# A recommendation tower on one core: layer 2 with activations as weights, layer 3 on VectorE

**Trace summary.** How to read it: one execution, slowest core, us unless ns; L and a number is a source line. 1 busy time by engine, 2 the same in 40 slices (tenths; PEclk the granted TensorE clock), 3 DMA queues, 4 the chain that set the end, 5 groups by cost and what they waited for, 6 DMA issues and landing times.

```text
span 120.4 us, 2030 instructions
## 1 busy us (share of the span) xinstructions
PE 111.9 (93%) x750; PEld 80.7 (67%) x750; DVE 73.0 (61%) x187; ACT 52.6 (44%) x122; POOL 71.9 (60%) x82
## 2 busy tenths in 40 slices
PE   5859999999999999999988999998999996998993
PEld 2224445454545545459987999797998795998790
DVE  6079999999797979402575365823467402357520
ACT  4040225261808052448467264457363495354121
POOL 5777777677777877777767777677777500000000
DMA  2699385847375997221212212121221200000000
GB/s 38 201 408 384 119 282 98 299 105 269 118 255 143 294 282 155 59 50 44 65 46 64 50 44 65 44 65 48 52 59 44 65 8 0 0 0 0 5 0 1
DMA packets 7428, 13.03 MB, mean 108 GB/s; under 512 B 3071, under 2 KB 3583, under 8 KB 7418
## 3 DMA queue, kind: packets, MB, share of 16 engines
q1 hardware_dynamic: 5114, 8.18, 21.6%
q0 software_dynamic: 2304, 4.72, 15.0%
HBM read 12.89 MB, written 0.00 MB: 107 GB/s over the span
## 4 chain that ended last, share of the span: by engine, by line
PE 80%; ACT 6%; DVE 5%; DMA 5%; issue 1%; SPq 1%
PE acc L413 36%; PE dots L444 24%; PE acc L477 8%; PE turn L436 5%; DMA table<-in_tbl 5%; DVE gram L370 4%; ACT feat_t L267 3%; PE dots L502 3%; PE turn L502 2%; PE dots L453 1%; PE dots L513 1%; ACT feat_t L260 1%; ACT gram L276 1%; DVE pairs L386 1%; PE turn L513 1%
## 5 line engine op out<-in xcount | busy, mean ns | idle before, releaser
L242 POOL DMA_INDIRECT raw<-in_tbl,ids_all x72 | 70.4, 978 | 22.6 <-issue 21.6
L370 DVE COPY_PREDICATED gram<-second,dots 27x104 f32<-27x104 int32 x64 | 17.9, 279 | 20.4 <-ACT gram L276 19.8
L444 PE MATMUL dots<-feat_t 128*123 128x108 f32 x256 | 28.8, 273 | 0.9 <-ACT feat_t L267 0.7
L444 PEld LDWEIGHTS dots<-feat_t 128*123 128x123 f32 x256 | 28.1, 187 | 1.7 <-ACT feat_t L267 1.1
L340 DVE TENSOR_SCALAR onehot<-ids_half,row_no 128x512 bf16<-128x512 f16 x64 | 20.0, 383 | 6.1 <-ACT ids_half L256 6.1
L276 ACT COPY gram<-dots 27x112 f32<-27x112 f32 x64 | 15.6, 243 | 16.0 <-PE dots L444 14.8
L260 ACT COPY feat_t<-acc 128x512 f32<-128x512 f32 x8 | 8.5, 1066 | 28.8 <-PE acc L413 28.8
L267 ACT COPY feat_t<-turn 128x512 f32<-128x512 f32 (+1 forms) x20 | 18.8, 982 | 4.4 <-PE turn L436 4.3
L413 PE MATMUL acc<-onehot,table 128*128 128x512 bf16 x64 | 16.6, 406 | 1.7 <-DMA table<-in_tbl 1.7
L413 PE MATMUL acc<-onehot,low 128*128 128x512 bf16 x64 | 15.1, 379 | 0.0
L413 PE MATMUL acc<-onehot,rest 128*128 128x512 bf16 x64 | 15.1, 379 | 0.0
(11 more groups left out here) (41 smaller groups left out, 62.8 us busy)
## 6 DMA issues: line engine op xcount, KB each, us to landing
table<-in_tbl SPq DMA_DIRECT2D x8, 512.0 KB, 4.3
ids_row<-in_ids_t SPq DMA_DIRECT2D x8, 256.0 KB, 4.6
raw<-in_tbl,ids_all POOLq DMA_INDIRECT x72, 2.6
w_pairs<-in_w_pairs SPq DMA_DIRECT2D x1, 756.0 KB
w<-in_W_top SPq DMA_DIRECT2D x1, 512.0 KB
bottom_t<-in_r_t SPq DMA_DIRECT2D x1, 256.0 KB, 8.6
w_bottom<-in_w_bottom SPq DMA_DIRECT2D x1, 256.0 KB
ids_all<-in_ids SPq DMA_DIRECT2D x1, 52.0 KB, 2.2
```

The lines of the kernel that those rows point to most:

```text
L242: nc.gpsimd.indirect_dma_start(out=raw[:, t, f - 1, :], out_offset=None, in_=tables[i], in_offset=bass.IndirectOffsetOnAxis(ap=ids_all[:, ...
L370: last = nc.vector.copy_predicated(gram[own, u * UQ:(u + 1) * UQ, 0:HALF], second[own], dots[u % 2][own, :, s * NF + KC:(s + 1) * NF])
L444: last = nc.tensor.matmul(dots[u % 2][0:GP, i, 0:SG * NF], feat_t[:, t, q].rearrange("d s f -> d (s f)")[:, 0:GP], feat_t[:, t, q, :, 0:NF ...
```

**Starting point.**

| | before |
|---|---|
| time, median of 3 runs | 122.99 us (122.79 to 123.83) |
| the profiled execution, time | 122.18 us |
| the profiled execution, span | 120.4 us |
| mean granted TensorE clock | 1.000 of full speed |
| busy: TensorE matmul / weight load | 93% / 67% |
| busy: VectorE / ScalarE / GpSimd | 61% / 44% / 60% |
| chain that ended last | PE 80%, ACT 6%, DVE 5%, DMA 5%, issue 1%, SPq 1% |

**Computes.**

```python
e = jnp.stack([tbl_0[ids[:, 0]], ..., tbl_25[ids[:, 25]]], axis=1)     # 512 samples, 26 tables, 128 wide
all_emb = jnp.concatenate([r_bottom_output[:, None, :], e], axis=1)   # 27 features
gram = jnp.einsum('bfd,bgd->bfg', all_emb, all_emb)
z = gram[:, _TRIU_I, _TRIU_J]                                         # 351 pairs
h = jnp.concatenate([z, r_bottom_output], axis=1)                     # 479
h = jnp.maximum(h @ W_top1 + b_top1, 0.0)                             # 512
h = jnp.maximum(h @ W_top2 + b_top2, 0.0)                             # 256
y = h @ W_top3                                                        # 1
```

**Modification.** Layer 2 swaps its operands: `h1` is the loaded weight (128 features x 128 samples) and W2 streams with 256 columns, so samples stand on partitions and 256 features lie along the row, in one PSUM bank. Four matmuls of 256 columns take the place of eight of 128. Bias, relu and layer 3 are two VectorE instructions (`head`): an add of a broadcast bias row, then max with zero, times a broadcast W3 row, summed along the row into one column of `y_col`. Layer 3 leaves TensorE and both relus of layer 2 leave ScalarE. W3 and b2 are loaded as rows broadcast over 128 partitions. `y` is stored once for each tile, one 4-byte value from each partition, in place of one row at the end. For the last tile but one the first half of layer 2 now stands whole ahead of the last group's turn.

```diff
         w1_pairs = sb("w1_pairs", [KR, CH, H1])
         w1_bottom = sb("w1_bottom", [D, H1])
         w2 = sb("w2", [128, O1, H2])
-        w3 = sb("w3", [128, O2])
+        w3_row = sb("w3_row", [TB, H2])
         b1 = sb("b1", [128, O1])
-        b2 = sb("b2", [128, O2])
+        b2_row = sb("b2_row", [TB, H2])
         h1 = sb("h1", [128, O1, TB])
-        h2 = sb("h2", [128, O2, TB])
-        y_row = sb("y_row", [1, BATCH])
+        h2 = sb("h2", [TB, H2])
+        weighed = sb("weighed", [TB, H2])
+        y_col = sb("y_col", [TB, TILES])
         ident = sb("ident", [128, 128])
         second = sb("second", [128, UQ, HALF], i32)
         row_int = sb("row_int", [RP, CHUNKS], i32)
...
         h1_dve = sem("h1_dve")
         acc2_done = sem("acc2_done")
         h2_ready = sem("h2_ready")
-        y_done = sem("y_done")
         y_ready = sem("y_ready")
         y_out = sem("y_out")
         TOWER = 6 * 16
...
         def top_half(words):
             return words.bitcast(bf16).rearrange("p (n two) -> p n two", two=2)[:, :, 1]
 
-        def acc2(t, o):
+        def acc2(t):
 
             if t < TILES - 2:
-                return dots[o][:, BANK // 128:, :].rearrange("p a b -> p (a b)")[:, 0:TB]
-            if t == TILES - 2:
-                return turn[0][:, o * TB:(o + 1) * TB]
-            return turn[o][:, 0:TB]
-
-        def acc3(t):
-            return (turn[1][:, 0:TB] if t == TILES - 2 else acc2(t, 0))[0:1, :]
+                return dots[0][:, BANK // 128:, :].rearrange("p a b -> p (a b)")[:, 0:H2]
+            return turn[t - (TILES - 2)][:, 0:H2]
 
         def groups_after(x):
 
...
             sp.dma_start(w1_bottom[:], w1_bottom_dram).then_inc(tower_in, 16)
             sp.dma_start(w2[:], w2_dram.rearrange("(c p) n -> p c n", p=128)).then_inc(tower_in, 16)
             with nc.allow_non_contiguous_dma(reason="one column of a few hundred values, once"):
-                sp.dma_start(w3[:], w3_dram.rearrange("(c p) one -> p (c one)", p=128)).then_inc(tower_in, 16)
                 sp.dma_start(b1[:], b1_dram.rearrange("(c p) -> p c", p=128)).then_inc(tower_in, 16)
-                sp.dma_start(b2[:], b2_dram.rearrange("(c p) -> p c", p=128)).then_inc(tower_in, 16)
-            sp.wait_ge(y_ready, TILES)
-            sp.dma_start(y_dram, y_row[:]).then_inc(y_out, 16)
-            sp.wait_ge(y_out, 16)
+            sp.dma_start(w3_row[:], w3_dram.rearrange("n one -> one n").broadcast_to((TB, H2))).then_inc(tower_in, 16)
+            sp.dma_start(b2_row[:], b2_dram.rearrange("(one n) -> one n", one=1).broadcast_to((TB, H2)),
+                         ).then_inc(tower_in, 16)
+            for t in range(TILES):
+                sp.wait_ge(y_ready, t + 1)
+                with nc.allow_non_contiguous_dma(reason="one value for each sample"):
+                    sp.dma_start(y_dram[:, t * TB:(t + 1) * TB].rearrange("one p -> p one"),
+                                 y_col[:, t:t + 1]).then_inc(y_out, 16)
+            sp.wait_ge(y_out, 16 * TILES)
 
         @block.gpsimd
         def _(pool):
...
                     last = nc.scalar.activation(h1[:, o, :], acc[0][:, o * TB:(o + 1) * TB], ACT.Relu,
                                                 bias=b1[:, o:o + 1])
                 last.then_inc(h1_act, 1)
-
-            def relu2(t):
-                for o in range(O2):
-                    act.wait_ge(acc2_done, t * O2 + o + 1)
-                    nc.scalar.activation(h2[:, o, :], acc2(t, o), ACT.Relu, bias=b2[:, o:o + 1]).then_inc(h2_ready, 1)
 
             halve_ids(0)
             halve_ids(1)
...
             for t in range(TILES):
                 for u in range(UNITS):
                     copy_first(t, u)
-                if t > 0:
-                    relu2(t - 1)
                 if t == 0:
                     for k in groups_beside(t)[:FILL]:
                         copy_group(k)
...
                 relu1(t)
                 for k in between[3:]:
                     copy_group(k)
-            relu2(TILES - 1)
 
         @block.vector
         def _(dve):
...
                                                      dots[u % 2][own, :, s * NF + KC:(s + 1) * NF])
                 last.then_inc(folded, 1)
 
-            def copy_y(t):
-                dve.wait_ge(y_done, t + 1)
-                nc.vector.tensor_copy(y_row[:, t * TB:(t + 1) * TB], acc3(t)).then_inc(y_ready, 1)
+            def head(t):
+
+                dve.wait_ge(acc2_done, t + 1)
+                nc.vector.tensor_tensor(h2[:], acc2(t), b2_row[:], ALU.add).then_inc(h2_ready, 1)
+                dve.wait_ge(h2_ready, t + 1)
+                nc.vector.scalar_tensor_tensor(weighed[:], h2[:], 0.0, w3_row[:], op0=ALU.max, op1=ALU.mult,
+                                               accum_out=y_col[:, t:t + 1]).then_inc(y_ready, 1)
 
             dve.wait_ge(tower_in, TOWER)
             for t in range(TILES):
...
                 nc.vector.tensor_copy(pairs_t[:, 1:, :].rearrange("k c b -> k (c b)"),
                                       bank(1)[0:KR, 0:(CH - 1) * TB]).then_inc(pairs_t_dve, 1)
                 if t > 0:
-                    copy_y(t - 1)
+                    head(t - 1)
                 dve.wait_ge(acc1_done, 2 * t + 2)
                 for o in range(OB, O1):
                     at = (o - OB) * TB
...
                 last.then_inc(h1_dve, 1)
                 if t + 2 < TILES:
                     clear_padding(t + 2)
-            copy_y(TILES - 1)
+            head(TILES - 1)
 
         @block.tensor
         def _(pe):
...
                 if chunks[-1] == CH - 1 and o % OB == OB - 1:
                     last.then_inc(acc1_done, 1)
 
-            def layer2(t, halves=(0, 1), outs=range(O2)):
-                if 0 in halves and 0 in outs:
-                    if t > 0:
-                        pe.wait_ge(y_ready, t)
+            def layer2(t, halves=(0, 1)):
+                if 0 in halves:
                     if t < TILES - 2:
                         pe.wait_ge(folded, (t + 2) * UNITS - 1)
-                    elif t == TILES - 2:
-                        pe.wait_ge(group_copied, len(ALL) - 1)
                     else:
-                        pe.wait_ge(group_copied, len(ALL))
-                shared = t == TILES - 2
+                        pe.wait_ge(group_copied, len(ALL) - 1 if t == TILES - 2 else len(ALL))
                 for half in halves:
                     if half == 0:
                         pe.wait_ge(h1_act, t + 1)
                     else:
                         pe.wait_ge(h1_dve, t + 1)
-                    for o in outs:
-                        if half == 0 and o == 1 and t < TILES - 2:
-                            pe.wait_ge(folded, (t + 2) * UNITS)
-                        for c in range(half * OB, (half + 1) * OB):
-                            last = nc.tensor.matmul(acc2(t, o), w2[:, c, o * 128:(o + 1) * 128], h1[:, c, :],
-                                                    start=(c == 0 and not (shared and o > 0)), stop=(c == O1 - 1),
-                                                    skip_group_check=shared)
-                        if half == 1 and not shared:
-                            last.then_inc(acc2_done, 1)
-                if shared and 1 in halves:
-                    last.then_inc(acc2_done, O2)
-
-            def layer3(t):
-                for c in range(O2):
-                    pe.wait_ge(h2_ready, t * O2 + c + 1)
-                    last = nc.tensor.matmul(acc3(t), w3[:, c:c + 1], h2[:, c, :], start=(c == 0), stop=(c == O2 - 1))
-                last.then_inc(y_done, 1)
+                    for c in range(half * OB, (half + 1) * OB):
+                        last = nc.tensor.matmul(acc2(t), h1[:, c, :], w2[:, c, :], start=(c == 0), stop=(c == O1 - 1))
+                if 1 in halves:
+                    last.then_inc(acc2_done, 1)
 
             def wake(n):
 
...
                 between = groups_beside(t)[FILL if t == 0 else 0:]
                 turn_pairs(t, 0)
 
-                if t > 0:
-                    layer3(t - 1)
-                else:
+                if t == 0:
                     turn_group(between[0])
                 layer1_pairs(t, 0, [0])
                 for c in range(1, CH):
...
                             turn_group(k)
                 if t == TILES - 2:
 
-                    layer2(t, [0], [0])
+                    layer2(t, [0])
                     turn_group(len(ALL) - 1)
-                    layer2(t, [0], range(1, O2))
             layer2(TILES - 1)
-            layer3(TILES - 1)
 
 
 def pair_rows(order):
```

**Effect.** Change in run time: +4.3%.

| | before | after |
|---|---|---|
| time, median | 122.79 us (122.14 to 123.83, 5 runs) | 128.11 us (127.57 to 131.78, 5 runs) |
| ratio after / before | | 1.0433 (95% interval 1.038 to 1.0486) |
| the profiled execution, time / span | 122.18 / 120.4 us | 131.78 / 130.0 us |
| DMA packets | 7428 | 7745 |
| last VectorE instruction ends | 118.85 us | 122.26 us |

The changed kernel is 4.3% slower.

What follows compares the result with a forecast made beforehand. TensorE was taken to set the pace, except at waits for the fold, ScalarE's group copies and the end. Terms -1.4 - 0.1 + 0.45 - 0.35 + 0.4 gave -1.0 us: 122.0 us, range 121.1 to 123.0.

Steps and rivals of the forecast that it cites:

- the term for the last store: End of kernel: last store, 1.5 us from issue to span's end, becomes 128 words of 4 bytes; 0.4 us added, a guess.
- 0.7 us for each of tiles 1 and 2: Tiles 1 and 2: layer 2 runs through without stopping, layer 1 resumes at about 94.15 instead of 94.82; 0.7 us gained each.
- 0.45 given back at the end of tile 2: End of tile 2: first half of layer 2 ahead of the last group's turn doubles, delaying the next Gram stage; about 0.45 lost.
- 0.45 from tile 3 on: Tile 3, bound by the fold: 0.1 us gained; at the end layer 2 saves 0.1 and the VectorE passes gain 0.25.
- The two VectorE passes: End: two passes of 256 columns, about 0.43 us each, 0.9 in all, replace relu, layer 3 and y copy; 0.25 gained.
- The strongest way to the other side: Scattered store takes 2.5 us longer than the row and the stop at the fold had hidden work: 124.4 us.
- The chance of 0.08 for slower: Whole kernel: chance 0.08 of slower by over 1%, against 0.53 within 1% and 0.39 faster by over 1%.
- the early stores lie off the path: Stores of the tiles before the last, with the added loads, were taken to lie off the path; no term in the sum.

**Why the prediction was wrong.**

The prediction was 122.0 us (121.1 to 123.0), a gain of 1.0 us; measured were 128.11 and a loss of 4.3%.

**The step that failed is the term for the last store.** The prediction added 0.4 us to the 1.5 that the row's store took, a guess from a gather of 128 rows that lands 2.6 us after its issue. But a gather reads 512-byte rows, and the store writes 128 neighbouring words of 4 bytes. The wait for the last store rose from 0.9 to 7.0 us. That is the main cause, shown by exchange of the store alone: with each tile's sums transposed in blocks and stored as four runs of 128 bytes, the kernel took 120.95 us and the wait 1.0; with only the last tile's store put back to words it took 127.2 and 7.0. The changed kernel took 126.88 beside these and the kernel before 121.9. So 0.95 us is gained by everything else, a transpose of 0.21 us that runs need included, and 6.25 lost by the last store. The net loss of 5.0 is 0.3 smaller than these two give, about what the transpose costs, which the changed kernel does not have.

**What makes the store slow is that its words are direct neighbours.** The same 128 words, written once more into a scratch tensor, landed within 1.9 us of their issue when they stood 512 or 16 bytes apart (ratios to the kernel before 0.9956 and 0.9948), and the final wait was 7.1 us when they stood side by side (1.0394). Their number matters little: 64 neighbouring words with two runs beside them still took 6.7 us. In the changed kernel the DMA engines are busy 1% of the 7.7 us between the last sum and the end, so hardly any of the time goes into moving data. Why neighbouring words are slow stays open: if the words of one block of memory were written one after another, about 1.5 us would have been left at 16 bytes, and nothing was left.

The Trainium skill, "DMA: Bandwidth & Descriptors", section "Specifications", says that below 512 bytes a transfer is read, modified and written back. No run here shows whether that happens, and size alone does not describe what was measured: 128-byte runs, and 4-byte words 16 bytes apart, are below 512 bytes as well, and landed in under 2 us. The same page of the Trainium skill, section "Rules for kernel authors", says that a last dimension that is not contiguous becomes one descriptor per element, and advises to rearrange it. The kernel with runs did so and gained 6.25 us on the last store; but the number of elements is not the reason here, since as many words 16 or 512 bytes apart landed quickly.

**The rest of the sum was right.** It had 0.7 us for each of tiles 1 and 2 (layer 2 no longer stops at the last fold, and layer 3 and ScalarE's relu no longer delay the copy of the turned pairs), 0.45 given back at the end of tile 2, and 0.45 from tile 3 on: 1.4 us in all. With runs for every tile, tile 1 was 0.78 shorter, tile 2 0.38, and from tile 3's Gram stage to the last sum 0.38: 1.5 us. At the end of tile 2 TensorE waits 0.68 us for the last group's copy instead of 0.23, the 0.45 given back. The two VectorE passes took 0.90 us, as the 0.9 of the prediction. Of the 1.5 us the time shows 0.95, since the end with runs is 0.65 longer than with the row (2.2 us from the sum to the end of the span instead of 1.55).

**The strongest way to the other side was named, at well under half its size.** The prediction gave 124.4 us for a scattered store that takes 2.5 us longer and a stop at the fold that had hidden work. The wait for the store was 6.1 longer, and the stop had hidden none: its removal gained what was forecast. The chance of 0.08 for slower went with the guess of 0.4, for which the trace before had no row: its only store was one row of 2 KB.

**That the early stores lie off the path held for the median, but they are not harmless.** With the last store in words, early words or early runs made no difference (126.88 and 127.2 us). With early words and runs for the last tile the kernel took 123.14 us, 2.2 more than with runs throughout: the third store, issued at about 113.0, is probably what ends last, at 120.2. The early words also hold gathers up. In that kernel the gathers issued between 78 and 84 us landed a median of 7.1 us after their issue, against 2.5 with runs throughout, though TensorE waited for none of them. In the two profiled executions of the changed kernel (131.78 and 129.05 us) it did wait for the last gathered group, 1.58 and 1.05 us, and the Gram stage behind took 8.82 and 8.70 us instead of 7.18. In both the granted clock averaged 0.81 of full speed over that stage, in part at the lower level of 1.2 GHz. Why the last group comes late in these two is not shown.

**What to carry to other kernels.**

When a change moves a result from one partition to a column over many, price the store as well as the compute: a column of neighbouring 4-byte words had a wait of 7 us at the end of the kernel, more than the layer that was made cheaper gained. One block transpose on VectorE (0.21 us here) turns it into a few runs and keeps the gain. A store's price is paid where nothing runs behind it, so look for the row of a store of the same form in the trace, and if there is none, give that term a wide range.

**What the hardware did that was not expected.**

- 128 words of 4 bytes side by side: 7.0 us of final wait. The same words 16 or 512 bytes apart: all stores landed within 1.9 us of the words' issue.
- 64 neighbouring words cost nearly as much as 128: 6.7 us from issue, against 7.35 (0.35 to issue and 7.0 of wait) with early runs and 128 words.
- The DMA engines are hardly busy meanwhile (share 0.01).
- After an early store of neighbouring words the gathers' packets take longer, at a lower rate. Between 82 and 86 us the DMA share is 1.16 at 36 GB/s with early words and runs for the last tile (first line; the share counts the time of every packet and can pass 1), and 0.26 at 69 GB/s with runs throughout (second line). The gathers issued between 78 and 84 us land a median of 7.1 us after their issue in place of 2.5:

```profile
82.00:86.00 4.00, 3.52 (x32) 3.41 (x32) 2.29 (x7) 1.51 (x6) 3.09 (x4) 1.00 1.16 36
82.00:86.00 4.00, 3.53 (x33) 3.53 (x33) 2.32 (x7) 1.39 (x5) 3.09 (x4) 1.00 0.26 69
```
